# Two graph-attention networks on one core: in the second, layer 0's transposes move from TensorE to VectorE

### What is the reference?

```python
def layer(h, params):                      # h: graphs x 64 x 384
    u = jnp.einsum('bid,bjd->bij', h, h) / temper
    a = jax.nn.softmax(u, axis=-1)
    delta = a * adjacency_matrix
    attn = delta / (jnp.sum(delta, axis=-1, keepdims=True) + 1e-10)
    hl, hs, hr = h @ wl.T + b_l, h @ ws.T + b_s, h @ wr.T + b_r
    diag_a = jnp.diagonal(attn, axis1=1, axis2=2)
    ctx = jnp.einsum('bij,bjd->bid', attn * upper, hl) + diag_a[..., None] * hs + jnp.einsum('bij,bjd->bid', attn * lower, hr)
    o = (ctx - ctx.mean(-1, keepdims=True)) / jnp.sqrt(ctx.var(-1, keepdims=True) + 1e-12) * g + beta
    return (jax.nn.relu(o), None)

x = _layernorm(x + network0(x, adj))
x = _layernorm(x + network1(x, adj))       # two such layers
```

### What was edited?

In layer 0 of the second network the head goes from TensorE's queue, for all groups but the first. Four DMAs for each group bring x with each run of 32 features of a row as a piece of 128 bytes, placed so that blocks of 32x32 lie where their transposes belong; three VectorE instructions then turn all blocks of a 128x512 stretch each (`turn_x`), into XT, which is now kept for two groups. ScalarE still copies the rounded part, now from XT, and GpSimd instead of VectorE subtracts it (`split_x`). In VectorE's order the scaling comes ahead of the first bias addition, the masking ahead of the residual, and the fourth residual addition goes to the end of the instance; GpSimd's diagonal goes to the end of the instance before. The score parts wait for the masking as well. Cut: declarations, blank lines and some context.

```diff
...
@@ -818,14 +818,14 @@
...
             order += rows[0] + rows[1] + rows[2] + rows[3][:1]
-            order += [] if last and k == INST - 1 else head
+            order += head if nl else []
             order += rows[3][1:]
...
-    HEAD = [("T", 0, 0, c) for c in range(KC)]
-    jobs = Plan(plan(False), plan(True), HEAD, skips=[("C", l, 0, 0) for l in range(LAYERS)])
+    jobs = Plan(plan(), plan(), [], skips=[("C", 0, 0, 0), ("C", 1, 1, 0)])
     BT = 2
+    BLOCK = 32
     SLOTS = 4
...
@@ -884,6 +885,8 @@
...
         atg = adj_t.rearrange("(g t q) i j -> g q i t j", q=2, t=GT)
+        xbg = x.rearrange("(g r i) (c q j) -> g q i c r j", r=GT * P // BLOCK, i=BLOCK, q=P // BLOCK, j=BLOCK)
+        XB_DMAS = P // BLOCK
...
@@ -897,15 +900,18 @@
...
-            def load_xt(step, g):
-                sp.dma_start(XT[:, :, :], xg[step * PAIR + g]).then_inc(xt_in, 16)
+            def load_xb(step, g):
+                for q in range(XB_DMAS):
+                    rows = XB[q * BLOCK:(q + 1) * BLOCK, :, :].rearrange("i c (r j) -> i c r j", j=BLOCK)
+                    sp.dma_start(rows, xbg[step * PAIR + g][q]).then_inc(xb_in, 16)
...
             load_a(0, 1)
-            load_xt(0, 1)
+            load_xb(0, 1)
             for l in range(LAYERS):
...
@@ -914,15 +920,15 @@
...
             with sp.Fori(0, STEPS - 1, 1) as it:
-                sp.wait_ge(bank_full, jobs.done(("T", 0, 1, KC - 1), it))
-                load_xt(it + 1, 0)
+                sp.wait_ge(xt_made, (it * PAIR + 2) * KC)
+                load_xb(it + 1, 0)
                 for g in range(PAIR):
...
                     load_a(it + 1, g)
+                sp.wait_ge(xt_made, (it * PAIR + 3) * KC)
+                load_xb(it + 1, 1)
                 sp.wait_ge(x_free[0], it + 1)
                 load_x(it + 1, 0)
-                sp.wait_ge(bank_full, jobs.done(("T", 0, 0, KC - 1), it))
-                load_xt(it + 1, 1)
                 store(it, 0)
...
@@ -941,28 +947,24 @@
...
-            def head(it, l, g, first=False):
-                if l == 0:
-                    if first:
-                        pe.wait_ge(x_in[0], 16)
+            def head(it, l, g):
+                pe.wait_ge(o_ready, it * PAIR + g + 1)
+                for c in range(KC):
+                    ps = start(("T", l, g, c), it)
+                    for t in range(GT):
+                        last = pe.transpose(ps[:, t * P:(t + 1) * P], O[g][:, t, c * P:(c + 1) * P], ident[:, :])
+                    last.then_inc(bank_full, 1)
+            def score_parts(it, l, g):
+                pe.wait_ge(em_done, it * INST + (l * PAIR + g + 1))
+                for c in range(KC):
+                    if l == 0:
+                        pe.wait_ge(xt_lo, (it * PAIR + g) * KC + c + 1)
                     else:
-                        pe.wait_ge(xt_in, (it * PAIR + g) * 16)
-                    src = X[0] if first else XT
-                else:
-                    pe.wait_ge(o_ready, it * PAIR + g + 1)
-                    src = O[g]
-                for c in range(KC):
-                    ps = start(("T", l, g, c), it - (l == 0 and g == 0))
-                    for t in range(GT):
-                        last = pe.transpose(ps[:, t * P:(t + 1) * P], src[:, t, c * P:(c + 1) * P], ident[:, :])
-                    last.then_inc(bank_full, 1 + jobs.behind if first and c == KC - 1 else 1)
-            def score_parts(it, l, g):
-                for c in range(KC):
-                    pe.wait_ge(drained, jobs.drained(("T", l, g, c), it - (l == 0 and g == 0)))
+                        pe.wait_ge(drained, jobs.drained(("T", l, g, c), it))
                     for t in range(GT):
...
@@ -1020,7 +1022,7 @@
...
                     project(it, l, g, 3, (UPPER,))
-                    if on:
+                    if following(k)[0]:
                         head(*ahead)
...
@@ -1030,7 +1032,11 @@
...
-            head(0, 0, 0, first=True)
+            pe.wait_ge(x_in[0], 16)
+            for c in range(KC):
+                for t in range(GT):
+                    last = pe.transpose(bank[c][:, t * P:(t + 1) * P], X[0][:, t, c * P:(c + 1) * P], ident[:, :])
+                last.then_inc(xt_made, 1)
             pe.wait_ge(identr_made, 1)
...
@@ -1044,11 +1050,20 @@
...
+            def split_x(it, g, first=False):
+                if not first:
+                    act.wait_ge(bank_full, jobs.done(("R", LAYERS - 1, g, (GT - 1, SELF)), it - 1))
+                for c in range(KC):
+                    act.wait_ge(xt_made, (it * PAIR + g) * KC + c + 1)
+                    src = bank[c][:, :] if first and g == 0 else XT[g][:, c, :]
+                    act.activation(HT[g][:, 0, c, :], src, ACT.Copy).then_inc(ht_hi, 1)
             def split_t(it, l, g):
                 for c in range(KC):
-                    name, step = ("T", l, g, c), it - (l == 0 and g == 0)
-                    act.wait_ge(bank_full, jobs.done(name, step))
-                    act.activation(HT[g][:, 0, c, :], bank[jobs.bank_of[name]][:, :], ACT.Relu if l else ACT.Copy).then_inc(ht_hi, 1)
+                    name = ("T", l, g, c)
+                    act.wait_ge(bank_full, jobs.done(name, it))
+                    act.activation(HT[g][:, 0, c, :], bank[jobs.bank_of[name]][:, :], ACT.Relu).then_inc(ht_hi, 1)
...
@@ -1093,21 +1108,26 @@
...
                     split_r(it, l, g, 1)
+                    if k == 0 and first:
+                        split_x(0, 1, first=True)
                     split_p(it, l, g)
...
                     split_r(it, l, g, 3, (UPPER,))
-                    if on:
+                    if following(k)[0]:
                         split_t(*ahead)
...
                         copy_hlo(*ahead)
+                    if k >= PAIR and not last:
+                        split_x(it + 1, k - PAIR)
+                    if on:
                         exps(*ahead)
...
-            split_t(0, 0, 0)
+            split_x(0, 0, first=True)
             copy_hlo(0, 0, 0)
...
@@ -1139,6 +1159,11 @@
...
+            def split_x(it, g):
+                for c in range(KC):
+                    pool.wait_ge(ht_hi, (it * INST + g) * KC + (c + 1))
+                    pool.tensor_tensor(HT[g][:, 1, c, :], XT[g][:, c, :], as_f32(HT[g][:, 0, c, :]), ALU.subtract).then_inc(xt_lo, 1)
             def split_r(it, l, g, t):
...
@@ -1170,22 +1195,29 @@
...
                     l, g = divmod(k, PAIR)
+                    ahead = (it + (k == INST - 1), *following(k))
                     on = not (last and k == INST - 1)
-                    diagonal(it, l, g)
                     split_r(it, l, g, 0)
                     split_r(it, l, g, 1)
+                    if k == 0 and first:
+                        split_x(0, 1)
                     split_p(it, l, g)
...
                     split_r(it, l, g, 3)
+                    if k >= PAIR and not last:
+                        split_x(it + 1, k - PAIR)
                     if k == 0 and not first:
...
                         masks(it + (k == INST - 1), following(k)[1])
+                    if on:
+                        diagonal(*ahead)
                     deviation(it, l, g)
             masks(0, 0)
+            diagonal(0, 0, 0)
             body(0, first=True)
...
@@ -1224,16 +1256,21 @@
...
+            def turn_x(it, g, first=False):
+                m = it * PAIR + g
+                dve.wait_ge(xb_in, m * (XB_DMAS * 16))
+                if not first:
+                    dve.wait_ge(xt_lo, (m - 1) * KC)
+                for c in range(KC):
+                    dve.transpose(XT[g][:, c, :], XB[:, c, :]).then_inc(xt_made, 1)
             def split_t(it, l, g):
                 for c in range(KC):
-                    ps = full(("T", l, g, c), it - (l == 0 and g == 0))
+                    ps = full(("T", l, g, c), it)
                     dve.wait_ge(ht_hi, (it * INST + (l * PAIR + g)) * KC + (c + 1))
                     hi, lo = as_f32(HT[g][:, 0, c, :]), HT[g][:, 1, c, :]
-                    before_loop = isinstance(it, int) and it == 0 and l == 0 and g == 0 and c == KC - 1
-                    if l == 0:
-                        dve.tensor_tensor(lo, ps[:, :], hi, ALU.subtract).then_inc(drained, 1 + jobs.behind if before_loop else 1)
-                    else:
-                        dve.scalar_tensor_tensor(lo, ps[:, :], 0.0, hi, ALU.max, ALU.subtract).then_inc(drained, 1)
+                    dve.scalar_tensor_tensor(lo, ps[:, :], 0.0, hi, ALU.max, ALU.subtract).then_inc(drained, 1)
...
@@ -1351,27 +1388,28 @@
...
                     ended = {}
-                    add_bias(it, l, g, 0, (UPPER, LOWER))
                     if k or not first:
                         ended.update(scale(it, before, pl, pg, range(0, 2)))
-                    add_bias(it, l, g, 0, (SELF,))
+                    add_bias(it, l, g, 0, (UPPER,))
                     if k or not first:
                         ended.update(scale(it, before, pl, pg, range(2, GT)))
```

(29 more changed lines are left out.)

### Where does the old version spend its time?

How to read it: one execution, slowest core, us unless ns; L and a number is a source line. 1 busy time by engine, 2 the same in 40 slices (tenths; PEclk the granted TensorE clock), 3 DMA queues, 4 the chain that set the end, 5 groups by cost and what they waited for, 6 DMA issues and landing times.

```text
span 1760.8 us, 31386 instructions
## 1 busy us (share of the span) xinstructions
PE 1702.4 (97%) x9938; PEld 1615.9 (92%) x9938; DVE 1371.3 (78%) x3191; ACT 643.2 (37%) x1402; POOL 856.3 (49%) x916
## 2 busy tenths in 40 slices
PE   8999999999999999999499999999999999999994
PEld 7999999999999999998499999999999999999994
DVE  5676676767667676767578989889798897988977
ACT  4333333433333343333333332333323333333332
POOL 5344544534454453444245555555455554555543
PEclk9999999999999999999799999999999999999997
DMA  8011120211112021111300201112011120111101
GB/s 267 5 59 61 40 80 3 74 43 58 60 39 80 3 74 43 59 39 46 120 25 31 84 0 54 60 36 78 0 55 59 36 78 0 60 54 36 55 1 36
DMA packets 82106, 92.05 MB, mean 52 GB/s; under 512 B 28784, under 2 KB 75888, under 8 KB 82032
## 3 DMA queue, kind: packets, MB, share of 16 engines
q1 hardware_dynamic: 82032, 91.24, 16.4%
HBM read 66.06 MB, written 25.17 MB: 52 GB/s over the span
## 4 chain that ended last, share of the span: by engine, by line
PE 46%; DVE 3%; issue 1%; POOL 0%; ACT 0%; POOLq 0%; DVEq 0%; ACTq 0%
PE core_bank L996 32%; PE core_bank L1008 7%; PE core_u L968 3%; PE core_bank L958 2%; PE core_u L988 1%; PE core_u L977 1%; PE core_u L980 1%; DVE n_hb L1256 0%; DVE n_em L1265 0%; DVE core_o L1297 0%; DVE n_st L1286 0%; DVE core_o L1321 0%; DVE core_o L1308 0%; POOL n_hl L1146 0%; DVE core_o L1282 0%
## 5 line engine op out<-in xcount | busy, mean ns | idle before, releaser
L996 PE MATMUL core_bank<-core_w,n_ht 128*128 128x384 f32 x3456 | 621.7, 336 | 0.9 <-DVE n_hb L1256 0.9
L996 PEld LDWEIGHTS core_bank<-core_w,n_ht 128*128 128x128 f32 x3456 | 597.9, 188 | 1.5 <-DVE n_hb L1256 1.2
L333 PE MATMUL core_bank<-n_ht,core_w 128*128 128x512 f32 x1728 | 406.3, 391 | 2.0 <-DVE core_w L605 2.0
L333 PEld LDWEIGHTS core_bank<-n_ht,core_w 128*128 128x128 f32 x1728 | 324.7, 189 | 67.9 <-POOL n_ht L513 2.4
L1146 POOL TENSOR_TENSOR n_hl<-n_hb,n_hl 128x384 fp32r<-128x384 f32 x256 | 259.9, 1034 | 133.8 <-ACT n_hl L1074 132.2
L1074 ACT ACTIVATE n_hl<-n_hb 128x384 fp32r<-128x384 f32 x256 | 128.0, 523 | 413.9 <-DVE n_hb L1256 413.9
L551 POOL TENSOR_TENSOR n_hl<-n_hb,n_hl 128x384 fp32r<-128x384 f32 x128 | 119.6, 945 | 207.2 <-ACT n_hl L443 207.2
L646 DVE TENSOR_TENSOR n_n<-core_bank,n_n 128x512 fp32r<-128x512 f32 x192 | 131.7, 687 | 108.6 <-ACT n_n L427 107.2
L356 PE MATMUL core_bank<-core_w,n_ht 128*128 128x384 f32 x1152 | 215.4, 337 | 0.0
L356 PEld LDWEIGHTS core_bank<-core_w,n_ht 128*128 128x128 f32 x1152 | 200.1, 188 | 2.5
L427 ACT ACTIVATE n_n<-core_bank 128x512 fp32r<-128x512 f32 x192 | 114.3, 596 | 231.2 <-PE core_bank L333 231.2
(11 more groups left out here) (119 smaller groups left out, 2212.6 us busy)
## 6 DMA issues: line engine op xcount, KB each, us to landing
n_f<-in_x_t SPq DMA_DIRECT2D x48, 256.0 KB, 4.4
core_x<-in_x SPq DMA_DIRECT2D x16, 768.0 KB, 4.6
x<-core_o SPq DMA_DIRECT2D x16, 768.0 KB, 3.7
core_x<-x SPq DMA_DIRECT2D x16, 768.0 KB, 4.5
out<-core_o SPq DMA_DIRECT2D x16, 768.0 KB, 3.9
n_xt<-x SPq DMA_DIRECT2D x15, 768.0 KB, 5.0
core_a<-in_adj SPq DMA_DIRECT2D x32, 64.0 KB, 3.0
n_at<-in_adj_t SPq DMA_DIRECT2D x32, 64.0 KB, 2.9
```

The costliest lines, as they stand in the source:

```text
L333: last = pe.matmul(ps[:, :], lhsT=W[l][side][a][:, k, c * P:(c + 1) * P], rhs=HT[g][b][:, k, :], start=(k == 0 and j == 0), stop=(k == KC ...
L996: last = pe.matmul(ps[:, 0:D], lhsT=HT[g][:, a, c, t * P:(t + 1) * P], rhs=W[l][m][b][:, c, :], start=(c == 0 and j == 0), stop=(c == KC - ...
```

### What were the times without the change?

| what | value |
|---|---|
| time, median of 3 runs | 1763.38 us (1761.39 to 1763.51) |
| the profiled execution | 1762.58 us, span 1760.8 us |
| TensorE busy over the span | 1702.4 us (97%) |
| VectorE, GpSimd, ScalarE busy | 1371.3, 856.3, 643.2 us (78%, 49%, 37%) |
| mean granted TensorE clock | 0.987 of full speed |
| DMA | 92.05 MB in 82106 packets, 28784 of them under 512 bytes |

### What did the forecast say?

The prediction took TensorE to set the pace in the second network, busy 815.10 of 820.00 us. Removed heads, 18.5 us, and about 2.5 us of stops made 21 us less: 1742 us expected, between 1736 and 1758, with 0.80 for faster.

### Faster or slower?

The edit hardly moved the run time (-0.44%).

The changed kernel took 1755.2 us (1751.16 to 1756.64), the kernel before 1762.1 us (1760.47 to 1764.51) in the same session: a ratio of 0.9956 with a 95% interval of 0.9946 to 0.9966, some 7 us less where 21 were forecast.

The account below looks back on a forecast made before the run.

Parts of the forecast that it names:

- Fifteen heads of 1.23 us leave TensorE's queue: Layer 0, second network: 15 of 16 heads leave TensorE, each a pack of twelve transposes of 1.23 us, 18.5 us less.
- TensorE's stops for VectorE: At the transposes' line TensorE waited 4.9 us in seven stops for bias additions; perhaps half, about 2.5 us, would go.
- VectorE keeps up: Second network, 900 to 1720 us: VectorE, busy 721.86 of 820.00 us, keeps up, so work leaving TensorE's queue leaves the time.
- GpSimd has room for the subtractions: Layer 0, second network: GpSimd, busy 435.29 of 820.00 us, takes over VectorE's three subtractions per head and has room.
- Three block transposes cost what three subtractions cost: On VectorE, per moved head: three block transposes of 512 columns replace three subtractions of 0.685 us at the same price.
- The load in runs of 128 bytes as the danger: New load: 6144 packets at 56 ns, 22 us per 768 KB; ten more would stall seven steps, near 1785 us; slower 0.14.

### Why the gain was a third of the forecast

The main cause: the change put three layer-0 subtractions of 1.3 us each into GpSimd's queue ahead of the final layer norm's deviation (`final_deviation`). In the last instance of every step but the final one VectorE, which goes in order, stood 2.2 us for that deviation and came late into the next instance. There TensorE stood 1.0 to 2.2 us for a PSUM bank, and in five steps it then passed part of 54 projections at the lower clock (11.2 instead of 9.7 us). With that one GpSimd instruction put ahead of the subtractions, and nothing else altered, the kernel took 1736.76 us instead of 1755.2 (1.5% instead of 0.4% less than the kernel before, each measured beside it), and the stop fell to 0.6 us.

Counted by instance (one layer of one group), the 7 us add up as 12 + 20 - 25. The kernel before lost 12 us to delays, and taking fifteen heads away is worth 20 us; but the eight first instances of the changed kernel took 25 us more than such an instance takes undisturbed, 20 of them in five steps. The measured time lies within the range given, 1736 to 1758 us, by luck: the loss in the first instances had no place in the sum, and neither had the reordering, which brought 12.8 us when it was made alone on the kernel before.

Point by point:

- Fifteen heads of 1.23 us leave TensorE's queue, 18.5 us in all. Right in kind, a little low. An instance with a head takes 26.94 us where TensorE never stops, one without a head 25.58 us: 1.36 us for each, about 20 us for fifteen.
- TensorE's stops for VectorE, of which half, 2.5 us, were to go. The term was missized, in both directions. All seven listed stops, 4.9 us, stood at packs of the x copy that the change removes. On the kernel before, a step's first instance took 28.56 and its last 27.21 us where an undisturbed one takes 26.94, so even more was to be had. The change instead brought new stops of 13.2 us between 900 and 1720 us, five of them with a lower clock behind.
- VectorE keeps up, and GpSimd has room for the subtractions, as both are busy for less than the stretch (721.86 and 435.29 of 820 us). This is the step that failed. VectorE's sum of work even fell, to 685.10 us, and GpSimd's rose to only 479.47. What counted was the place in GpSimd's queue: a deviation of 1.0 us, for which VectorE waits, stood behind 3.8 us of work whose result TensorE needs only some 23 us later. GpSimd had begun that work late, after 2.3 us without ScalarE's copies of the same data; whether earlier copies would have served as well was not tried.
- The new orders had no term in the sum. On the kernel before, without any other part of the change, they took it from 1763.78 to 1751.02 us: VectorE's scaling fell from 869 to 613 ns each, its multiplication by the gain (L1297) from 871 to 613, and TensorE's stops vanished. Which of the new orders brings how much was not tried apart. So the move of the transposes, as it was made, cost about 5 us on top (0.9956 against 0.9928 of the kernel before, barely clear of the noise, as the intervals end at 0.9946 and 0.9944), and with the deviation ahead of the subtractions it brought about 13 (0.9852). What this lacks of 20 us is again in the first instances, which took 7 us more than undisturbed ones.
- A second delay made five of the stops longer, and only these had the lower clock behind them. VectorE stood 2.23 us for the deviation in seven steps, but TensorE stood 1.01 and 1.34 us in two of them and 2.15 to 2.21 in the other five. In these five, and only there, VectorE also stood 0.9 us ahead of the scaling, with nothing but its own earlier work to wait for. They are the five places where the loop over the steps starts its body again, and the stops of 0.57 to 0.86 us that were left with the deviation put first lie there too. That the loop's turn is the reason is argued from the place; no run removed it.
- Three block transposes cost what three subtractions cost. Right: 681 and 685 ns each.
- The load in runs of 128 bytes as the danger, at 56 ns a packet and 22 us for 768 KB. It did not come. Each of the four DMAs of a group landed 3.0 to 4.4 us after its issue, and VectorE never waited for one. The mean price over all packets of the kernel before, 53,000 of 82,000 of them of 512 bytes or more, was no measure of small ones.

In the first step a smaller loss shows: the four issues of the new load hold the queue for 4.21 us where one issue took 0.60, the constants behind it land later, VectorE waits 10.1 instead of 6.3 us for them, and the first instance takes 27.41 us instead of 26.97, although its head has gone. It was not tried apart.

Why the scaling is cheaper in the new order fits the Trainium skill, SBUF — State Buffer, section "Who interferes with whom": a VectorE instruction with two SBUF inputs contends with a GpSimd instruction that reads SBUF, and the ports that the two engines share are an exclusive lock. The trace agrees: on the kernel before, two scalings started at 1173.96 us and took 1.89 us beside GpSimd's subtractions that began at 1174.21; with the scaling moved ahead of the first bias addition, whose result those subtractions need, two take 1.15 us. With only the bias additions put first again in the changed kernel, the mean went from 613 back to 871 ns. The kernel before:

```profile
1173.96 1.89 DVE L1308 SCALAR_TENSOR_TENSOR core_o<-core_o,n_fc,n_beta 128x384 f32<-128x384 f32 x2
```

```profile
1174.21 2.51 POOL L1146 TENSOR_TENSOR n_hl<-n_hb,n_hl 128x384 fp32r<-128x384 f32 x2 [1.52 <-ACT n_hl L1074]
```

### What carries over to other kernels?

Before work goes to an engine with idle time, look at what stands behind it in that engine's queue and who waits for that: a short instruction that another engine needs goes ahead of long ones that are needed late. Where the bounding engine has no slack, the engine that frees its buffers has to be read by instance and not by its share of busy time, since a delay of 2 us once a step is hidden in a share of 84%. When a change has several parts, price each by itself, the reordering too: here it brought more alone (12.8 us) than the whole change (7 us).

### What did the hardware show that was not expected?

- TensorE had been busy without a break for 7.7 us and more at the full clock (1.00) when it stood 2.2 us; behind the stop its granted clock averaged 0.57 to 0.60 over the next 4 us, and 54 matmuls took 11.1 to 11.2 instead of 9.7 us, in five of five such stops. Behind stops of 0.6 to 1.4 us the same matmuls took 9.6 to 9.7 us. The lower clock cost about 7.5 us in these five steps, beside 11 us of standing.
- Even tiny VectorE instructions are held up beside GpSimd: a tensor_scalar of 128x4 took 0.86 us instead of 0.17 while the subtractions ran, and with the deviation put first the 128x4 instruction behind it, started 0.07 us after a subtraction began, took 1.25 us instead of 0.16.
- Small pieces were cheap: the load in pieces of 128 bytes made 85,200 packets more, net of those it replaced, and raised the queue's share only from 16.4% to 18.7%, about 7 ns of a DMA engine's time for each packet more (18.7% of 16 x 1753.2 us less 16.4% of 16 x 1760.8 us, over 85,200).
